# Delta rule written out; attention with shuffled denominators, third parts written by the subtraction, and a shorter split of the maxima

### What does this kernel compute?

```python
def step(S, inp):                                  # delta rule, 6 heads
    qt, kt, vt, gt, bt = inp
    S = S * jnp.exp(gt)[..., None, None]
    v_new = vt - jnp.einsum('bhk,bhkv->bhv', kt, S)
    S = S + bt[..., None, None] * (kt[..., :, None] * v_new[..., None, :])
    o = jnp.einsum('bhk,bhkv->bhv', qt, S)
    return (S, o)
...
scores = jnp.einsum('bqhd,bkhd->bhqk', q, k) / jnp.sqrt(jnp.asarray(d, q.dtype))   # 8 heads, d = 8
band = jnp.abs(idx[:, None] - idx[None, :]) <= local_size
scores = jnp.where(band[None, None], scores, neg)
attn = jax.nn.softmax(scores, axis=-1)
o = jnp.einsum('bhqk,bkhd->bqhd', attn, v).reshape(n, t, e)
o = o @ w_out.T + b_out
o = jnp.transpose(o, (0, 2, 1))
y = jax.nn.relu(o) * encodings
out = jnp.einsum('nit,io->not', y, w_ct) + b_ct[None, :, None]
```

### What was edited?

The delta rule's loop is written out, so that every engine runs all pairs in a straight line. In attention, the matmul that spread the sums of weights is gone: VectorE spreads row 8 of each group of 32 with a stream shuffle from bO into a new tile `den`, ahead of the copy of bO, and ScalarE reads `den`. GpSimd's second subtraction for queries and keys writes the third bf16 part itself, so that ScalarE's third cast and the tile r2 are gone; ScalarE's second cast moves from step 3 to step 2 of a unit, ahead of the Ln and Exp. The split of the maxima has four operations, three of them in a chain, where it had five in a chain.

```diff
@@ -211,14 +211,8 @@
 
         def run_pairs(eng, both):
 
-            for i in (-2, -1, 0, 1):
+            for i in range(-2, PAIRS + 1):
                 both(i, i % 2, Parts(i))
-            with eng.Fori(1, PAIRS // 2 - 2) as t:
-                both(2 * t, 0, Parts(4))
-                both(2 * t + 1, 1, Parts(4))
-            for i in range(PAIRS - 4, PAIRS):
-                both(i, i % 2, Parts(i))
-            both(PAIRS, 0, Parts(PAIRS))
 
         @block.tensor
         def _(pe):
@@ -966,18 +960,17 @@
         xn = sb("b_xn", [P, HID])
         r0 = sb("b_r0", [P, 2 * KEYS])
         r1 = sb("b_r1", [P, 2 * KEYS])
-        r2 = sb("b_r2", [P, 2 * KEYS])
         parts = sb("b_parts", [P, 2, 3, KEYS], BF16)
         QS = [sb(f"b_QS{p}", [P, 2 * NH, KEYS], BF16) for p in range(2)]
         KS = [sb(f"b_KS{p}", [P, 2 * NH, KEYS], BF16) for p in range(2)]
         VA = [sb(f"b_VA{p}", [P, 2, 2 * NH, 32]) for p in range(2)]
         nm = sb("b_nm", [P, 2, NH])
         n1 = sb("b_n1", [P, 2, NH])
-        n2 = sb("b_n2", [P, 2, NH])
         NPt = sb("b_NP", [P, 2, 3, NH], BF16)
         MT = sb("b_MT", [3 * NH, KEYS], BF16)
         PT = [sb(f"b_PT{k}", [P, 2, SPAN]) for k in range(4)]
         Os = sb("b_Os", [P, 2 * KEYS])
+        den = sb("b_den", [P, 2 * KEYS])
         lD = sb("b_lD", [P, 2 * KEYS])
         rDn = sb("b_rDn", [P, 2 * KEYS])
         On = [sb(f"b_On{b}", [P, 2 * KEYS]) for b in range(2)]
@@ -1009,7 +1002,6 @@
         r0_s = sem("b_r0")
         part_s = [sem(f"b_part{j}") for j in range(3)]
         r1_s = sem("b_r1")
-        r2_s = sem("b_r2")
         v_s = sem("b_v")
         got = [sem(f"b_got{p}") for p in range(2)]
         max_mm = sem("b_max_mm")
@@ -1022,7 +1014,7 @@
         exp_s = sem("b_exp")
         pv_mm = sem("b_pv_mm")
         o_s = sem("b_o")
-        den_mm = sem("b_den_mm")
+        den_s = sem("b_den")
         ln_s = sem("b_ln")
         on_s = sem("b_on")
         out_mm = sem("b_out_mm")
@@ -1129,7 +1121,6 @@
 
             def project_qk(i):
                 pe.wait_ge(xn_s, i + 1)
-                after(pe, ln_s, 4 * i - 9)
                 after(pe, r0_s, 2 * i)
                 for n, w in enumerate((wq, wk)):
                     m = nc.tensor.matmul(m0[:, n * KEYS:(n + 1) * KEYS], w[:, :], xn[:, :], start=True, stop=True)
@@ -1159,7 +1150,7 @@
                 m.then_inc(max_mm, 1)
 
             def turn_max(u):
-                pe.wait_ge(np_s, 5 * (u + 1))
+                pe.wait_ge(np_s, 4 * (u + 1))
                 after(pe, mt_s, u)
                 for c in range(2):
                     m = nc.tensor.transpose(m2h[0:3 * NH, c * P:(c + 1) * P],
@@ -1194,10 +1185,6 @@
                                          skip_group_check=True, tile_position=(0, r))
                 m.then_inc(pv_mm, 1)
 
-            def sums(u):
-                pe.wait_ge(o_s, u + 1)
-                nc.tensor.matmul(m0[:, :], seld[:, :], Os[:, :], start=True, stop=True).then_inc(den_mm, 1)
-
             def out_project(i):
                 pe.wait_ge(on_s, 2 * (i + 1))
                 for g in range(2):
@@ -1218,12 +1205,6 @@
                     if n == 1 and b == 1 and (not isinstance(t, int) or i >= 1):
                         pe.wait_ge(mt_s, u + 1)
                         combine(i - 1)
-                    if n == 2 and not first:
-                        if b == 1 and has_tile(t, k, 2):
-                            pe.wait_ge(r0_s, 2 * (i + 3))
-                        else:
-                            after(pe, ln_s, 2 * (u - 1))
-                        sums(u - 1)
                     if n == 6 and has_next_unit(t, k):
                         if b == 1 and (not isinstance(t, int) or i >= 1):
                             pe.wait_ge(x_s, i)
@@ -1258,9 +1239,6 @@
             project_v(1)
             slot.engine = pe
             run_slots(slot)
-            last = UNITS - 1
-            pe.wait_ge(ln_s, 2 * last)
-            sums(last)
             out_project(TILES - 1)
             combine(TILES - 1)
 
@@ -1278,7 +1256,7 @@
 
             def part(i, j):
 
-                src, ready = ((r0, r0_s), (r1, r1_s), (r2, r2_s))[j]
+                src, ready = ((r0, r0_s), (r1, r1_s))[j]
                 act.wait_ge(ready, (2 if j == 0 else 1) * (i + 1))
                 nc.scalar.copy(parts[:, :, j, :], src[:, :].rearrange("p (w t) -> p w t", w=2)).then_inc(part_s[j], 1)
 
@@ -1289,9 +1267,9 @@
                                      ACT.Exp).then_inc(exp_s, 1)
 
             def inverse_sums(u):
-                act.wait_ge(den_mm, u + 1)
+                act.wait_ge(den_s, u + 1)
                 after(act, on_s, u)
-                nc.scalar.activation(lD[:, :], m0[:, :], ACT.Ln).then_inc(ln_s, 1)
+                nc.scalar.activation(lD[:, :], den[:, :], ACT.Ln).then_inc(ln_s, 1)
                 act.wait_ge(ln_s, 2 * u + 1)
                 nc.scalar.activation(rDn[:, :], lD[:, :], ACT.Exp, scale=-1.0).then_inc(ln_s, 1)
 
@@ -1311,10 +1289,10 @@
                     exps(u, n)
                     if n == 1 and b == 0 and has_tile(t, k, 2):
                         norm(i + 2)
-                    if n in (0, 3, 6) and b == 1 and has_tile(t, k, 2):
+                    if n in (0, 2) and b == 1 and has_tile(t, k, 2):
                         if n == 0:
                             act.wait_ge(saved[1 - p], 32 * (t + p + 1))
-                        part(i + 2, n // 3)
+                        part(i + 2, n // 2)
                     if n == 2 and not first:
                         inverse_sums(u - 1)
                     if n == 5 and has_next_unit(t, k):
@@ -1325,12 +1303,12 @@
                     relu(i - 1)
 
             norm(0)
-            for j in range(3):
+            for j in range(2):
                 part(0, j)
             norm(1)
             turned(0)
             act.wait_ge(saved[0], 32)
-            for j in range(3):
+            for j in range(2):
                 part(1, j)
             slot.engine = act
             run_slots(slot)
@@ -1385,7 +1363,7 @@
             def maximum(u, n):
                 dve.wait_ge(max_mm, SUB * u + n + 1)
                 if n == 0:
-                    after(dve, np_s, 5 * u)
+                    after(dve, np_s, 4 * u)
                 hp, qt = n // 2, n % 2
                 nc.vector.tensor_reduce(nm[:, qt, 2 * hp:2 * hp + 2],
                                         bM[n % 2][:, 0:2 * SPAN].rearrange("p (h k) -> p h k", h=2),
@@ -1393,12 +1371,15 @@
 
             def take_o(u):
                 dve.wait_ge(pv_mm, GROUPS * (u + 1))
-                after(dve, den_mm, u)
                 after(dve, on_s, u)
+                after(dve, ln_s, 2 * u - 1)
+                dve.sem_inc(held, 1)
+                nc.vector.stream_shuffle(den[:, :], bO[:, :], [D8] * 32).then_inc(den_s, 1)
                 nc.vector.tensor_copy(Os[:, :], bO[:, :]).then_inc(o_s, 1)
 
             def divide(u, b, i):
                 dve.wait_ge(ln_s, 2 * (u + 1))
+                dve.wait_ge(o_s, u + 1)
                 after(dve, out_mm, i)
                 nc.vector.tensor_tensor(On[b][:, :], Os[:, :], rDn[:, :], ALU.mult).then_inc(on_s, 1)
 
@@ -1450,31 +1431,36 @@
                 nc.gpsimd.memset(KS[p][64:P, :, :], 1.0).then_inc(zeroed_k, 1)
             pool.wait_ge(zeroed, ZEROED)
 
-            def rest(i, j):
-
-                src, dst, done = ((r0, r1, r1_s), (r1, r2, r2_s))[j]
-                pool.wait_ge(part_s[j], i + 1)
-                after(pool, part_s[j + 1], i)
-                nc.gpsimd.tensor_tensor(dst[:, :].rearrange("p (w t) -> p w t", w=2),
-                                        src[:, :].rearrange("p (w t) -> p w t", w=2), parts[:, :, j, :],
-                                        ALU.subtract).then_inc(done, 1)
+            def halves(buf):
+                return buf.rearrange("p (w t) -> p w t", w=2)
+
+            def rest(i):
+
+                pool.wait_ge(part_s[0], i + 1)
+                after(pool, part_s[1], i)
+                after(pool, part_s[2], i)
+                nc.gpsimd.tensor_tensor(halves(r1[:, :]), halves(r0[:, :]), parts[:, :, 0, :], ALU.subtract
+                                        ).then_inc(r1_s, 1)
+
+            def last_part(i):
+                pool.wait_ge(part_s[1], i + 1)
+                nc.gpsimd.tensor_tensor(parts[:, :, 2, :], halves(r1[:, :]), parts[:, :, 1, :], ALU.subtract
+                                        ).then_inc(part_s[2], 1)
 
             def split_max(u):
                 pool.wait_ge(max_s, SUB * (u + 1))
                 after(pool, mt_mm, u)
                 pool.sem_inc(held, 1)
-                s = 5 * u
+                s = 4 * u
                 nc.gpsimd.tensor_copy(NPt[:, :, 0, :], nm[:, :, :]).then_inc(np_s, 1)
                 pool.wait_ge(np_s, s + 1)
                 nc.gpsimd.tensor_tensor(n1[:, :, :], nm[:, :, :], NPt[:, :, 0, :], ALU.subtract).then_inc(np_s, 1)
-                pool.wait_ge(np_s, s + 2)
```

(23 more changed lines are left out.)

### What did one profiled run look like?

The page is one execution under the profiler, slowest core; times in us unless marked ns, Lnnn a source line. Parts: engine busy times, 40 slices in busy tenths (PEclk is TensorE's granted clock), DMA queues, the critical chain, the costliest instruction groups (busy, mean ns, idle before and its releaser), DMA issues. The chain is left out here.

```text
span 1999.1 us, 50613 instructions
## 1 busy us (share of the span) xinstructions
PE 1538.6 (77%) x17941; PEld 1034.0 (52%) x17941; DVE 1142.2 (57%) x2718; ACT 862.6 (43%) x1913; POOL 426.7 (21%) x646
## 2 busy tenths in 40 slices
PE   4899899898999837888788889888888855604662
PEld 3677777777777724444444444444444433403552
DVE  4877686776878524455445445445545436895331
ACT  4666555555566312444444444444444432301110
POOL 1222111121112011221121221112122100003773
PEclk9999999999999967999999899899999985556776
DMA  4000000000000011222221212221122223104775
GB/s 132 2 3 3 3 2 3 3 3 3 2 2 3 3 51 46 65 62 69 69 69 56 59 59 69 69 69 59 59 65 60 70 100 109 56 3 99 160 163 123
DMA packets 81776, 105.29 MB, mean 53 GB/s; under 512 B 14320, under 2 KB 75024, under 8 KB 76816
## 3 DMA queue, kind: packets, MB, share of 16 engines
q1 hardware_dynamic: 73936, 92.75, 15.4%
q0 software_dynamic: 7680, 10.33, 3.3%
HBM read 75.45 MB, written 31.00 MB: 53 GB/s over the span
## 5 line engine op out<-in xcount | busy, mean ns | idle before, releaser
L1288 ACT ACTIVATE b_PT<-b_bS 128x384 f32<-128x384 f32 x512 | 245.9, 488 | 381.3 <-PE b_bS L1179 380.3
L1390 DVE TENSOR_REDUCE b_nm<-b_bM 128x2 f32<-128x384 f32 x512 | 261.9, 551 | 94.3 <-PE b_bM L1156 82.2
L1151 PE MATMUL b_bM<-b_band,b_identb 128*128 128x384 bf16 x512 | 177.7, 347 | 74.1 <-DMA b_QS<-b_scratch 42.4
L1398 DVE COPY b_Os<-b_bO 128x512 f32<-128x512 f32 x64 | 44.2, 691 | 310.6 <-PE b_bO L1192 310.6
L1174 PE MATMUL b_bS<-b_band,b_identb 128*128 128x384 bf16 x512 | 176.3, 344 | 6.5 <-DMA b_QS<-b_MT 5.0
L1156 PE MATMUL b_bM<-b_KS,b_QS 72*128 72x192 bf16 x1024 | 176.6, 255 | 0.0
L1179 PE MATMUL b_bS<-b_QS,b_KS 128*128 128x192 bf16 x1024 | 174.9, 254 | 0.0
L650 DVE SCALAR_TENSOR_TENSOR a_y<-a_zp,a_cw,a_y 128x256 f32<-128x256 f32 x336 | 143.0, 485 | 32.9 <-ACT a_zp L451 31.7
L1192 PE MATMUL b_bO<-b_PT,b_VA 128*32 128x192 f32 x2048 | 148.1, 364 | 5.2 <-ACT b_PT L1288 0.5
L319 PE MATMUL a_L<-a_Ti,a_AL 64*64 64x64 f32 x3072 | 114.9, 229 | 44.3 <-ACT a_oq L525 28.0
L1156 PEld LDWEIGHTS b_bM<-b_KS,b_QS 72*128 72x128 bf16 x1024 | 104.7, 102 | 63.0 <-issue 28.9
(11 more groups left out here) (208 smaller groups left out, 3097.2 us busy)
## 6 DMA issues: line engine op xcount, KB each, us to landing
b_KS<-b_scratch SPq DMA_DIRECT2D x96, 192.0 KB
b_QS<-b_scratch SPq DMA_DIRECT2D x96, 192.0 KB
b_scratch<-b_parts SPq DMA_DIRECT2D x64, 192.0 KB, 2.3
e_wgu<-in_w_gu SPq DMA_DIRECT2D x48, 192.0 KB, 3.3
e_rows<-e_hw SPq DMA_DIRECT2D x32, 152.0 KB, 1.8
e_wdn<-in_w_dn SPq DMA_DIRECT2D x48, 96.0 KB, 3.6
b_ctx<-in_ctx SPq DMA_DIRECT2D x32, 128.0 KB, 2.0
e_acc<-x_residual SPq DMA_DIRECT2D x2, 2048.0 KB, 11.8
```

The costliest lines, as they stand in the source:

```text
L1151: nc.tensor.matmul(o[:, 0:2 * SPAN].rearrange("p (h k) -> p h k", h=2), identb[:, :], band[:, qt:qt + 1, :].to_broadcast([P, 2, SPAN]), st ...
L1288: nc.scalar.activation(PT[n % 4][:, :, :].rearrange("p h t -> p (h t)"), bS[n % 2][:, 0:2 * SPAN], ACT.Exp).then_inc(exp_s, 1)
L1390: nc.vector.tensor_reduce(nm[:, qt, 2 * hp:2 * hp + 2], bM[n % 2][:, 0:2 * SPAN].rearrange("p (h k) -> p h k", h=2), AX.X, ALU.max, negate ...
```

### How long did it take before?

| what | us |
| --- | --- |
| median of three runs (lowest, highest) | 1995.68 (1990.48, 1995.77) |
| the profiled execution: its own time, its span | 2001.02, 1999.1 |
| PE, DVE, ACT, POOL busy in the span | 1538.6, 1142.2, 862.6, 426.7 |
| PE, DVE, ACT, POOL busy from 690 to 1560 us (attention, 870 us) | 704.5, 413.6, 378.0, 172.3 |
| PE waits for the split maxima (attention), 32 times | 68.7 |
| PE waits for the stacked QS and KS by DMA, 23 times | 42.4 |
| PE waits for the reduced maxima, 30 times | 30.4 |
| VectorE copies bO, mean of 64 | 0.691 each |
| those copies for three units in a row start at | 1009.45, 1022.24, 1037.34 |
| next matmul after the sums matmul of 1013.03 starts at | 1013.91 |

### What was predicted before the run?

In attention no engine is full and TensorE paces it, with pauses. The loop's 24 us and attention's 57 us (2.0 us a tile, 31 tiles, less a few) make 81 us less: 1915 us, with 1875 to 1948 us 8 times in 10.

### Did it help?

New time over old: 0.9535, so faster.

The changed kernel takes 1902.63 us (median of four, 1893.24 to 1910.93); the kernel before took 1995.72 us beside it. The ratio is 0.9535, 95% interval 0.9501 to 0.9569: 93 us less. The profiled execution took 1910.93 us with a span of 1909.1 us, 90.0 us less than the profiled one before.

The account below looks back on a forecast made before the run.

Parts of the forecast that it names:

- Writing out the loop saves four back edges of 6.0 us, 24 us: Delta rule: pairs over the back edge come 45.6 us apart, written-out ones 39.6 us; four back edges save about 24 us.
- Attention gains 57 us: Attention: 2.0 us less a tile over 31 tiles, 62 us, less a few where prologue and end differ.
- Of the wait for the transposed maxima in the second unit 1.5 us go: Attention, second unit: 1.5 of TensorE's 2.24 us go; cast about 1.5 us earlier, split's chain about 0.4 us shorter.
- The removed matmul saves 0.9 us in the second unit: Attention: without the sums matmul the next one starts 0.9 us sooner, counted in full only in the second unit.
- in the first the shuffle costs a net 0.5 us: Attention, first unit: TensorE already waits 0.94 us for VectorE's maxima, so the removed matmul is paid back; net loss 0.5 us.
- the 2.5 us that were summed for it: Attention, second unit: gains of 1.5 us (maxima wait), 0.9 us (removed matmul) and 0.1 us (reload).
- -2.0 predicted: Attention, per tile of two units: 1.5 + 0.9 + 0.1 - 0.5 = 2.0 us less.
- The reload starts earlier and gains 0.1 us: Attention: the stacked reload starts earlier, but the shuffle takes most of that 1.2 us wait's place; 0.1 us gained.
- The shuffle costs what the copy does, 0.69 us: Attention, both units: VectorE reads the output bank twice, putting 0.69 us more ahead of the next maxima.
- The way to a slower kernel, a shuffle of 3 us: Attention, all 64 units: shuffle from PSUM costs some 3 us, not 0.69, giving about 2060 us; slower had chance 0.03.

### Why was the prediction right in its total, and wrong in how attention's gain comes about?

1915 us was predicted, 81 us less than before; 1902.6 us was measured, 93 us less. What set the outcome: about 25 us come from writing out the delta rule's loop, and 58 from attention. In attention TensorE paces the kernel. A tile of two units became 1.8 us shorter (27.0 to 25.2 us), and TensorE's waits in it changed little, 4.0 to 3.8 us; what went is mainly work, two matmuls of 0.88 us a tile that spread the sums of weights. But no single edit brings the 58 us. Runs with the loop written out and the shorter split of the maxima, from the first to the last copy of the output bank, one execution each, give:

| attention, us | sums by matmul | sums by shuffle |
| --- | --- | --- |
| three casts, ScalarE's second at step 3 | 832.9 | 854.7 |
| two casts, the second at step 2 | 826.6 | 792.5 |

(With two casts, the second at step 3, and the shuffle it was 857.1 us: the third cast does not count, the second one's place does.) The kernel before took 850.6 us: the shorter split of the maxima alone brings 18 us. The earlier cast alone brings 6 us more, the shuffle alone loses 22 us, and both together bring 40 us. The timed executions agree in kind: as ratios to the kernel before, in the table's order, 0.9785, 0.9862, 0.9756 and 0.9535, each to within about 0.0035. By them the shuffle loses 15 us with the late cast and gains 44 us with the early one; the 6 us of the earlier cast alone are not clear of the intervals.

- **Writing out the loop saves four back edges of 6.0 us, 24 us.** Right. The four distances of 45.6 us became 39.4 us, the stage ends 25.2 us sooner, and with the loop alone put back the last pair came 25.9 us later again. At a back edge VectorE stood 2.96 us with no engine to wait for.
- **Attention gains 57 us.** Right as a sum, 58.1 us, but through terms that do not stand alone, and in part by luck: two terms were off in opposite ways (below), and the clock, which no term mentions, was down about as long in both kernels, 70 of 600 us before and 63 after.
- **Of the wait for the transposed maxima in the second unit 1.5 us go, by the earlier cast and the shorter chain of the split.** The wait went wholly, 2.2 us a tile; the shorter chain took 0.46 us of it by itself. But the 1.5 us were taken as a gain that does not hang on the other edits. Without the shuffle the earlier cast is worth 0.2 us a tile, because TensorE stands at the reload of the stacked queries and keys instead (2.0 us a tile; 1.2 us with the cast late). With the shuffle it is worth 62 to 65 us: the pause of 1.78 us at the maxima, followed 4.4 us later by a pause of 1.42 us for VectorE, left TensorE at half its clock for some 7 us in every tile of the 600 us read. An estimate of the clock's part comes from the unit lengths: at the full clock a first unit of the changed kernel takes 13.4 us, with 6.8 us at the lower level 15.2 to 15.9 us, and with the cast late every one takes 15.2 us. So 1.1 us a tile (15.1 less the changed kernel's mean of 13.9), some 35 of the 65 us, go with the clock, and 0.9 us in the second unit with the wait. Filling the first pause with matmuls whose values nobody reads points the same way: the useful work behind it started no sooner, but attention fell from 857.1 to 825.8 us in the profiled execution and the granted clock of the stage rose from 0.87 to 0.95. (That is the trace of a faster execution. Over four timed executions, of which two kept a clock of 0.89 and two only 0.87, the ratios give about 13 us, with overlapping intervals, so the size of the clock's part is not settled.) The prediction had no clock in it at all.
- **The removed matmul saves 0.9 us in the second unit, and in the first the shuffle costs a net 0.5 us.** The directions were right: the second unit went from 14.24 to 11.29 us, the first from 12.77 to 13.94 us. The first unit's loss was mis-sized, 1.2 us for 0.5 us: TensorE now waits a second time for the maxima, 0.76 us. With the matmul back and the shuffle out, the waits for the maxima fell from 1.9 to 0.6 us a tile; how much of that is the time that the matmul gave VectorE, and how much the shuffle's own time on VectorE, was not separated. The second unit gained 2.95 us against the 2.5 us that were summed for it. The two errors nearly cancel, -1.8 us a tile measured for -2.0 predicted.
- **The reload starts earlier and gains 0.1 us.** The gain is nil. The save to DRAM that it follows did not move: its transfers are issued 0.8 us after VectorE starts to read the finished bank in both kernels (1010.28 us before, 1014.39 us after), behind the maxima's rows and the context in the DMA queue, while the third part is ready 1.9 us ahead of them before and 5.1 us after. The wait, taken as 1.2 us from one unit, was 0.7 us a tile on average and stayed so.
- **The shuffle costs what the copy does, 0.69 us.** Right: 0.63 us start to start. The Trainium skill's page "VectorE: DVE Perf Modes", section "The perf-mode tier table (the rule you actually need)", has about 2400 ns for a stream shuffle of 2048 elements in a partition (bf16 in SBUF; for fp32 and PSUM it names the same mode, 1x); an estimate from it for the 512 elements here is 600 ns, and the trace agrees, with 0.63 us from start to start and 0.73 us of duration. The way to a slower kernel, a shuffle of 3 us, is thereby out.
- **A cost that was not counted:** moving the cast ahead of Ln and Exp delays the next exponentials, and TensorE waits 0.6 us a tile for them. In the kernels with the cast late this wait does not show.

A few microseconds lie outside the two sums. Behind the last copy of the bank 4.4 us were gained; they go at least in part with the sums matmul, as the three kernels that have it take 372.8 to 374.1 us from there to the end, and the five without it 367.6 to 371.2 us. The 2.3 us between the last pair and the first copy, in which attention's first casts and split lie, were not looked into. Whether the shorter chain of the split still counts with cast and shuffle in place was not tried. What holds VectorE for 3 us at a back edge is not shown; four of the five transfers of one instruction queue in a turn of the loop lie within 10 us around it, which points at the loading of instructions.

### What carries over to other kernels?

Price an edit by the wait that would come next, not by the wait that it removes: here the same shuffle lost 22 us or gained 34 us of attention, according to where one cast stood. Where TensorE has two pauses a few microseconds apart, read the granted clock in short stretches behind them; removing one of them can be worth more than its length (here 2.0 us a tile for a pause of 1.78 us). Where units of the same instructions differ in length, sort them by the time that the clock was down in them. A hardware loop with a long body is worth checking for a back edge that no engine explains, by comparing the distances of pairs inside and outside it.

### What did the hardware show?

- TensorE's clock changed level inside a stage that looks evenly busy. In the kernel before, around the end of the 2.2 us pause at the maxima, it fell for 3.4 us or more in most tiles and stayed up in others, with the same instructions. Of two second units there with the same waits (2.2 us for the maxima, 1.2 us for the reload), the one from 995.65 us, with the clock up, took 13.8 us, and the one from 1022.24 us, with 3.4 us at the lower level, 15.1 us. In the kernel with the cast late and the shuffle, it was low for some 7 us in all tiles between 820 and 1420 us, behind pauses of 1.78, 0.56 and 1.42 us with work between them. At the lower level matmuls of 384 columns follow each other after 0.32 us, at the higher one after 0.17 us. The Trainium skill's page "TensorE: Matmul & The Clock Gate", section "What's actually happening", says that the clock knows two states, 1.2 and 2.4 GHz, and that activity decides between them; the granted clock of 0.50 or 1.00 in all but the stretches of change agrees.
- A back edge of the hardware loop cost 6.0 to 6.2 us for the program as a whole, four times out of four (45.6 to 45.8 us between two pairs instead of 39.6 us).
